# Routed expert blocks: rows gathered ahead on signals of their own, and the router weights' products moved between blocks

## The chip, the cores and the metric

The kernel runs on one NeuronCore of a Trainium2 chip. The metric is the device time of one execution in microseconds, median of several.

## What is computed

A pre-norm decoder of four layers, L0 to L3, on x of 8 batches x 256 positions x 128 features in float32. Each layer adds an attention, a cross attention with a context, and a feed-forward part. The change touches the feed-forward parts of layers L2 and L3, which route every token to two of eight experts:

```python
# L3; L2 is the same with a softmax ahead of the choice and gelu in place of relu
logits = flat_x @ W_router + b_router
top_vals, top_idx = jax.lax.top_k(logits, TOP_K)            # TOP_K = 2, NUM_EXPERTS = 8
router_weights = jax.nn.softmax(sparse_logits, axis=-1)
for e in range(NUM_EXPERTS):
    h = jax.nn.relu(flat_x @ W1[e] + b1[e])                  # 128 -> 512
    y = h @ W2[e] + b2[e]                                    # 512 -> 128
    final_output = final_output + y * w[:, None]             # w: the token's weight for e, 0 if not chosen
```

Since the weights w multiply y, the part of b2 is a product of its own: router weights (tokens x 8) times b2 (8 x 128).

## The kernel before

**Streams and stages.** The 8 batches are split over two streams, 0 and 1, of four batches each (`ITEMS` = 4). Each stream walks through twelve stages: L0a, L0x, L0f, L1a, L1x, L1f, L2a, L2x, L2f, L3a, L3x, L3f (attention, cross attention, feed-forward of a layer). Beside its main walk each stream has a second one, "ahead", in which the norm and the projections of a coming item are made. Every engine has its program written as generators, one per walk, and `alternate` (L2863) takes steps from the four walks by a table of numbers, `TURNS`: each character is how many steps the next walk takes. So the order on every engine is fixed when the program is built, and an engine that waits holds back the other stream's work behind it.

**A routed stage (L2f, L3f).** In the walk ahead (`route_ahead`, L1228, L2104, L2474) each of the stream's four items is normalised and routed, and GpSimd scatters its rows (128 features, two numbers more) into `sorted_x` in DRAM, sorted by expert. Then the stream computes 23 blocks of 128 rows: 8 first blocks, one per expert (`E`), whose weights lie in SBUF, and 15 further ones (`MORE`), block q of which can belong to any expert, so its 512 KB of weights and its 65 KB of rows are fetched at an address that is read from a list. A block n on TensorE is `turn` (one transposition of its rows, L1284), `up` (4 products 128x128x128 into PSUM), `down` (4 products); the order is up(n), turn(n+1), down(n-1). VectorE copies the transposed rows (L2245) and the result y (L2256), ScalarE makes the activations (L1445), GpSimd writes y to `back` in DRAM by an indirect DMA (L2498) of two y buffers in turn. At the end SyncE fetches `back` (into `got`, which lies in kz), and VectorE adds it to x with the router weights (`place_w`, L1779).

**The fetches.** SyncE issues them in `sorted_experts` (L2789), all at L2600. After y of block n = q+4 it fetches weights and rows of further block q, one after the other on the same signal `lanes[q % 4]`; `turn` of that block waits for both:

```python
p.wait_ge(s.lanes[q % 4], lane_base(w, q % 4) + 32 * (q // 4 + 1))
```

The rows have 8 buffers (`block_rows`, in skew_room), the weights 4 (`block_w`, in P and kz).

**The router weights' products.** After the last block TensorE turns the router weights w into wT (two lots of 4 transpositions, L1326), ScalarE copies them to SBUF (in skew_room), TensorE multiplies wT by b2 (two lots of 4), and VectorE adds the results to x, all behind the blocks.

**What follows L2f.** The walk ahead makes the front of L3a (`front_rope`): norm of x (a power on GpSimd, L2432), transposition (L692), q, k, v, a second power on GpSimd (L2571), rotation, transposition (L1373), then two trips through DRAM (`stacks`) before the first scores `qs,kz` of L3a. GpSimd also clears kz for it (L2516).

## Time and profile before

| | |
|---|---|
| median of 3 runs | 2138.96 us (2137.08 to 2145.56) |
| the profiled execution | 2136.79 us, its span 2135.0 us |
| PE (TensorE) busy | 1742.4 us (82%) |
| DVE (VectorE) busy | 1441.7 us (68%) |
| ACT (ScalarE) busy | 1048.8 us (49%) |
| POOL (GpSimd) busy | 459.0 us (21%) |

### The profile page before, as it was taken

To read this page: it belongs to the slowest core of one execution; us is meant where nothing else is said; L and a number is where in the kernel's file an instruction comes from. 1 tells how busy PE (TensorE), PEld (TensorE's weight loads), DVE (VectorE), ACT (ScalarE), POOL (GpSimd) and SP (SyncE) were. 2 spreads that over 40 slices of the span, in tenths; PEclk is the share of its full clock that TensorE was granted. 3 is DMA by queue.
4 is the path that set the end of the run, shared out by engine and by line. 5 is a ranking of instruction groups with operands and counts; after the bars stand their busy time and mean duration, and the time that the engine had idled before them with its cause. 6 is when DMAs were issued, how large, how long until landed. Compare 5 with 4: busy or idle time off the path is not lost.

```text
span 2135.0 us, 39853 instructions
## 1 busy us (share of the span) xinstructions
PE 1742.4 (82%) x14536; PEld 1353.6 (63%) x14536; DVE 1441.7 (68%) x4894; ACT 1048.8 (49%) x2588; POOL 459.0 (21%) x448
## 2 busy tenths in 40 slices
PE   6588899999999387788899788899886957877687
PEld 5455686666676265455788576777655945655587
DVE  6679713777777496697887867777775356748744
ACT  3267524666666366576432355455433525642253
POOL 3300100000000200000355500000155454403543
PEclk9889999999999698899999899899987978996698
DMA  4143292000000778788200233322204734331257
GB/s 175 44 107 101 83 341 69 1 1 1 1 1 1 197 214 253 210 228 234 102 1 1 69 78 88 91 73 72 69 22 132 232 111 104 100 132 41 92 177 239
DMA packets 210603, 228.95 MB, mean 107 GB/s; under 512 B 15508, under 2 KB 178732, under 8 KB 209768
## 3 DMA queue, kind: packets, MB, share of 16 engines
q1 hardware_dynamic: 205416, 216.10, 34.9%
q0 software_dynamic: 4992, 10.30, 1.4%
q8 instruction: 116, 1.90, 0.4%
q14 instruction: 79, 0.65, 0.1%
HBM read 130.96 MB, written 94.98 MB: 106 GB/s over the span
## 4 chain that ended last, share of the span: by engine, by line
PE 47%; DVE 26%; DMA 11%; ACT 5%; POOL 5%; issue 4%; SPq 3%; DVEq 0%; ACTq 0%
PE banks L688 41%; DMA skew<-region 3%; ACT P L1445 3%; PE banks L1003 3%; DMA stacks<-region 3%; SPq L2600 2%; DVE P L1771 2%; POOL route L2571 2%; DVE region L1838 2%; DVE region L1771 2%; DVE P L2008 2%; DMA kz<-stacks 1%; POOL sorted L2483 1%; DMA skew_room<-sorted 1%; DVE route L1771 1%
## 5 line engine op out<-in xcount | busy, mean ns | idle before, releaser
L2432 POOL TENSOR_TENSOR norms<-norms,consts 128x2 f32<-128x2 f32 x112 | 80.5, 719 | 1234.0 <-DVE norms L1775 1233.5
L1445 ACT ACTIVATE P<-P,negm 128x256 f32<-128x256 f32 x512 | 240.3, 498 | 127.5 <-DVE negm L2008 66.3
L1445 ACT ACTIVATE P<-banks 128x512 f32<-128x512 f32 (+2 forms) x392 | 188.2, 510 | 165.3 <-PE banks L688 162.8
L1782 DVE TENSOR_REDUCE negm<-banks 128x2 f32<-128x512 f32 (+1 forms) x264 | 150.8, 591 | 46.6 <-PE banks L688 42.9
L688 PE MATMUL banks<-kz,qs 128*128 128x256 bf16 (+1 forms) x512 | 123.5, 276 | 39.0 <-DMA kz<-stacks 22.4
L688 PE MATMUL banks<-region 128*32 128x256 f32 (+6 forms) x922 | 127.1, 370 | 26.8 <-ACT region L1445 13.1
L688 PE MATMUL banks<-xnT,region 128*128 128x256 f32 x544 | 141.8, 395 | 5.9 <-ACT xnT L1445 5.9
L1445 ACT ACTIVATE region<-banks 128x384 f32<-128x384 f32 (+3 forms) x213 | 105.0, 503 | 69.2 <-PE banks L688 51.5
L688 PE MATMUL banks<-bands,identb 128*128 128x160 bf16 (+1 forms) x768 | 138.5, 245 | 0.0
L688 PE MATMUL banks<-qs,kz 128*128 128x256 bf16 (+2 forms) x512 | 114.8, 266 | 16.6 <-ACT P L1445 9.1
L688 PE MATMUL banks<-qv,region 128*128 128x256 bf16 (+2 forms) x512 | 112.2, 262 | 14.5 <-ACT P L1445 11.4
L688 PE MATMUL banks<-kz,region 128*128 128x256 f32 x512 | 120.2, 382 | 2.5 <-DVE skew_room L1771 1.4
L688 PEld LDWEIGHTS banks<-region 128*128 128x128 f32 (+3 forms) x922 | 80.3, 163 | 57.4 <-ACT region L1445 23.1
L688 PEld LDWEIGHTS banks<-xnT,region 128*128 128x128 f32 x544 | 100.6, 196 | 22.9 <-ACT xnT L1445 8.2
L2498 POOL DMA_INDIRECT back<-mask,block_to x92 | 88.4, 961 | 103.6 <-DVE mask L2256 101.2
L2028 DVE CUSTOM_DVE_ANT_0 P<-banks,region 128x256 f32<-128x256 f32 x256 | 92.7, 419 | 25.2 <-PE banks L688 12.7
L688 PEld LDWEIGHTS banks<-kz,region 128*128 128x128 f32 x512 | 96.6, 191 | 17.5 <-DVE skew_room L1771 3.5
L688 PE MATMUL banks<-region,identb 128*128 128x256 bf16 x384 | 100.9, 290 | 0.0
L688 PE MATMUL banks<-P,region 128*32 128x256 f32 (+6 forms) x1408 | 92.0, 326 | 5.9 <-DVE P L1771 4.0
L688 PE MATMUL banks<-maskT,identb 128*128 128x256 bf16 x384 | 95.4, 280 | 0.0
L688 PE MATMUL banks<-region,qv 128*128 128x256 bf16 (+2 forms) x384 | 81.6, 272 | 16.6 <-ACT region L1445 6.8
L1771 DVE TENSOR_TENSOR x<-x,banks 128x256 f32<-128x256 f32 (+1 forms) x112 | 43.8, 403 | 74.3 <-PE banks L688 73.6
(288 smaller groups left out, 4510.1 us busy)
## 6 DMA issues: line engine op xcount, KB each, us to landing
stacks<-region SPq DMA_DIRECT2D x178, 192.0 KB, 3.0
sorted<-qs SPq DMA_DIRECT2D x4, 4160.0 KB
skew<-region SPq DMA_DIRECT2D x64, 256.0 KB
qs<-stacks SPq DMA_DIRECT2D x24, 408.0 KB
kz<-stacks SPq DMA_DIRECT2D x48, 192.0 KB
skew<-region SPq DMA_DIRECT2D x64, 128.0 KB
skew_room<-skew SPq DMA_DIRECT2D x32, 256.0 KB
P<-skew SPq DMA_DIRECT2D x32, 256.0 KB, 4.1
```

The source lines that it names most:

```text
L688: return p.e.matmul(o, lhsT, rhs, start=start, stop=stop)
L1003: i = p.e.transpose(s.T[:, k * S + t * 128:k * S + (t + 1) * 128], s.P[:, n // 2 % 2, n % 2, t, k * 128:(k + 1) * 128], ident)
L1445: return a.e.activation(o, i, f, **kw)
L1771: return v.e.tensor_tensor(o, a, b, op)
L1782: return v.e.tensor_reduce(o, a, AX, op, negate=negate)
L1838: step(v.e.tensor_copy(dst, t.unsqueeze(1).to_broadcast([128, dst.shape[1], S])))
L2008: m = v.e.tensor_tensor_reduce(Pq[:, t, :], bank[:, t * S:(t + 1) * S], addend(t), -1.0, 3.0e38, ALU.add, ALU.min, s.negm[:, t, i:i + 1])
L2028: m = v.e.tensor_tensor_reduce(Pq[:, t, :], s.bank[par][:, t * S:(t + 1) * S], rel[:, h, 128 - 128 * t:128 - 128 * t + S], -1.0, 3.0e38, A ...
L2432: g.e.tensor_tensor(room[:, :, 0], room[:, :, 0], pows[:, :], ALU.pow).then_inc(done, 1)
L2498: g.e.indirect_dma_start(s.back[:, :], to, s.block_y[:, n % 2, :], None).then_inc(s.stored[n % 2], 16)
L2571: g.e.tensor_tensor(half, norm2, half_pow[:, :].unsqueeze(2).to_broadcast([128, TOK, n_qk]), ALU.pow).then_inc(s.rstd_ready, 1)
L2600: d.e.dma_start(dst, src).then_inc(sem, 16)
```

## The change

Of a further block, the rows get signals of their own (`rows_in`, two per stream, of which one is the older signal `m_stack`). Rows of block n are now fetched after y of block n, for all n from 0 to 14, which is 8 blocks ahead of their use and not 4; from the third on, SyncE first waits until the rows fetched two before have landed. The weights are fetched after the same y as before. `turn` waits for the rows alone, `up` for the weights. The router weights' products come in two lots within the blocks, after `down` of blocks 9 to 12 (`BIASES`), through banks T and V, and wT moves from skew_room to `s.base`. The table `TURNS` is a new one for all five engines, from its first line on.

```diff
     "tensor": (...
-        "10010022001101330031001200110023003100120032001200230011002200510034003300101003100110311002003300110030011300"
+        "10130031100600130021001300330031004200310034001300230111024100320101003200110033003110120030200100330010100300"
...
-        self.wT = skew_space[0:E, 0:B // 2 * S].rearrange("e (a c) -> e a c", a=2)
+        self.rows_in = [signal("rows_in"), self.m_stack]
+        s.wT = s.base[0:E, :]
...
     def lane_base(w, k):
-        return 32 * (PAIRS // 2) * ITEMS + w * (32 * len(range(k, MORE, 4)) + 16)
+        return 32 * (PAIRS // 2) * ITEMS + w * (16 * len(range(k, MORE, 4)) + 16)
+    def rows_before(w, q):
+        return (16 * 2 * ITEMS if q % 2 else 0) + 16 * (w * len(range(q % 2, MORE, 2)) + q // 2)
+    BIASES = [10, 12]
...
 # TensorE: turn, up, and the loop over blocks
-                        p.wait_ge(s.lanes[q % 4], lane_base(w, q % 4) + 32 * (q // 4 + 1))
+                        p.wait_ge(s.rows_in[q % 2], rows_before(w, q) + 16)
...
                     p.wait_ge(*turned)
+                    if n >= E:
+                        p.wait_ge(s.lanes[q % 4], lane_base(w, q % 4) + 16 * (q // 4 + 1))
...
+                def weights_turned(a):
+                    yield
+                    p.wait_ge(s.routed, ITEMS * (w + 2))
+                    p.clear(s, "T")
+                    for n in range(2 * TOK):
+                        i = p.e.transpose(s.T[0:E, n * 128:(n + 1) * 128], s.w[:, TOK * a + n // TOK, n % TOK, :], ident)
+                    i.then_inc(s.to_scalar, 1)
+                    p.fill(s, "T", s.hidden)
+                    hidden["w"] = p.free[s.n, "T"]
+                def biases(a):
+                    yield
+                    p.wait_ge(*hidden["w"])
+                    p.wait_ge(load_sem["b2"], 16)
+                    p.clear(s, "V")
+                    for n in range(2 * TOK):
+                        i = mm(s.V[:, n * D:(n + 1) * D], s.wT[:, n * 128:(n + 1) * 128], b2[0:E, :])
+                    i.then_inc(s.to_vector, 1)
+                    p.fill(s, "V", s.x_part)
...
                     if n:
                         yield from down(n - 1)
+                    if n in BIASES:
+                        yield from weights_turned(BIASES.index(n))
+                    if n - 1 in BIASES:
+                        yield from biases(BIASES.index(n - 1))
                 yield from down(BLOCKS - 1)
-                for a, (name, bank) in enumerate((("T", s.T), ("S0", s.S0))):
...
 # SyncE
+            def row(q):
+                row_of[q] = d.e.value_load(s.list[0:1, q:q + 1], min_val=0, max_val=SORTED_ROWS - 128)
             def weights(q):
-                row_of[q] = d.e.value_load(s.list[0:1, q:q + 1], min_val=0, max_val=SORTED_ROWS - 128)
...
             def rows_in(q):
-                dma(s.block_rows[:, q % 8, :], s.sorted_x[w][bass.DynSlice(row_of[q], 128), :], s.lanes[q % 4])
+                if q >= 2:
+                    d.wait_ge(s.rows_in[q % 2], rows_before(w, q))
+                dma(s.block_rows[:, q % 8, :], s.sorted_x[w][bass.DynSlice(row_of[q], 128), :], s.rows_in[q % 2])
...
-            for n in itertools.chain(range(4), range(8, MORE + 4)):
+            for n in range(MORE + 4):
                 yield
                 d.wait_ge(s.y_out, BLOCKS * w + n + 1)
-                if n < 4:
+                if n >= 8:
+                    weights(n - 4)
+                if n < MORE:
+                    if n >= 4:
+                        row(n)
                     rows_in(n)
-                else:
-                    weights(n - 4)
-                    rows_in(n - 4)
```

ScalarE's copy of wT and VectorE's additions to x move with the products (at `n in BIASES` and `n - 1 in BIASES`).

What the new table does to the order shows at three places. In the rows, a number behind a name is the stream; `skew_room` holds the rows of the blocks, `region1`, `region2`, `P`, `kz` as the first operand of a product into `banks` with no other named, or beside each other, is `up`, and a product with `OTp` or `OT` is `down`.

TensorE at the end of L2f, before: stream 0 has finished its blocks and turns its router weights; its front of L3a (`perm,xn_0`) comes when stream 1 has one `down` left.

```order
L1326 MATMUL banks_0<-perm,w_0 8x128 x8
L688 MATMUL banks_0<-b2rows,skew_room_0 128x128 x8
L1284 MATMUL banks_1<-perm,skew_room_1 128x128
L688 MATMUL banks_1<-kz_1,OTp_1 128x128 x4
L688 MATMUL banks_1<-region1,P_1 128x128 x4
L1284 MATMUL banks_1<-perm,skew_room_1 128x128
L688 MATMUL banks_1<-P_1,OT_1 128x128 x4
L688 MATMUL banks_1<-region1,kz_1 128x128 x4
L688 MATMUL banks_1<-P_1,OTp_1 128x128 x4
L692 MATMUL banks_0<-perm,xn_0 128x128 x2
L688 MATMUL banks_1<-kz_1,OTp_1 128x128 x4
L688 MATMUL banks_0<-perm,xnT_0 128x192 x2
```

The same place now, from stream 0's last `down` (the first row) on: stream 1 still turns its own first router weights within the blocks.

```order
L698 MATMUL banks_0<-kz_0,OTp_0 128x128 x4
L698 MATMUL banks_1<-region1,P_1 128x128 x4
L1294 MATMUL banks_1<-perm,skew_room_1 128x128
L698 MATMUL banks_1<-P_1,OT_1 128x128 x4
L698 MATMUL banks_1<-region1,kz_1 128x128 x4
L1294 MATMUL banks_1<-perm,skew_room_1 128x128
L698 MATMUL banks_1<-P_1,OTp_1 128x128 x4
L1328 MATMUL banks_1<-perm,w_1 8x128 x4
L698 MATMUL banks_1<-region1,kz_1 128x128 x4
```

Behind stream 0's last `down` of L2f stood 3 `up` and 5 `down` of stream 1; now 14 and 15 stand there, with stream 0's front and the first four pairs of its scores among them.

POOL at the same place, before: the stores of y (`back`), the two powers (norms, route) and the clearing of kz for stream 0.

```order
L2498 DMA back1<-mask_1,block_to_1 2176x128 x2
L2432 TENSOR_TENSOR norms_0<-norms_0,consts 128x2
L2498 DMA back1<-mask_1,block_to_1 2176x128 x2
L2516 MEMSET kz_0 128x4096
L2498 DMA back1<-mask_1,block_to_1 2176x128
L2571 TENSOR_TENSOR route_0<-route_0,consts 128x40
L2432 TENSOR_TENSOR norms_1<-norms_1,consts 128x2
```

And now:

```order
L2517 DMA back1<-mask_1,block_to_1 2176x128 x3
L2451 TENSOR_TENSOR norms_0<-norms_0,consts 128x2
L2517 DMA back1<-mask_1,block_to_1 2176x128
L2535 MEMSET kz_0 128x4096
L2590 TENSOR_TENSOR route_0<-route_0,consts 128x40
L2517 DMA back1<-mask_1,block_to_1 2176x128 x6
L2451 TENSOR_TENSOR norms_0<-norms_0,consts 128x2
L2517 DMA back1<-mask_1,block_to_1 2176x128 x2
L2590 TENSOR_TENSOR route_0<-route_0,consts 128x40
L2517 DMA back1<-mask_1,block_to_1 2176x128 x3
```

Eleven stores of stream 1 now stand behind stream 0's first long power, and three of them behind its second.

TensorE in L3f where stream 1's first block begins (the first `skew_room_1`), before:

```order
L688 MATMUL banks_0<-region2,OTp_0 128x128 x4
L688 MATMUL banks_0<-region1,P_0 128x128 x4
L1284 MATMUL banks_0<-perm,skew_room_0 128x128
L688 MATMUL banks_0<-region2,OTp_0 128x128 x4
L688 MATMUL banks_0<-region1,P_0 128x128 x4
L1284 MATMUL banks_1<-perm,skew_room_1 128x128
```

And now:

```order
L698 MATMUL banks_0<-kz_0,OT_0 128x128 x4
L1328 MATMUL banks_0<-perm,w_0 8x128 x4
L698 MATMUL banks_0<-region1,P_0 128x128 x4
L1294 MATMUL banks_0<-perm,skew_room_0 128x128
L698 MATMUL banks_0<-P_0,OTp_0 128x128 x4
L1294 MATMUL banks_1<-perm,skew_room_1 128x128
```

Stream 0 had 10 `up` and 8 `down` of its 23 behind it when stream 1 began; now it has 14 and 13, and both lots of its router weights are turned.

## Rows read from the trace of the kernel before

**Rows 1.** Windows by stage: length, busy PE, PEld, DVE, ACT, POOL, PEclk, DMA share, GB/s.
```profile
1640.00:1720.00 80.00, 77.39 (x685) 76.11 (x684) 27.27 (x118) 46.87 (x164) 38.19 (x41) 1.00 0.67 214
1720.00:1770.00 50.00, 18.41 (x114) 15.87 (x114) 34.07 (x126) 6.89 (x18) 26.71 (x11) 0.62 0.31 91
1770.00:1900.00 130.00, 107.88 (x1450) 80.60 (x1451) 77.84 (x280) 84.16 (x191) 45.80 (x14) 0.97 0.35 91
1900.00:2040.00 140.00, 91.20 (x542) 71.38 (x535) 106.80 (x494) 30.71 (x100) 53.58 (x60) 0.71 0.28 92
2040.00:2115.00 75.00, 71.81 (x631) 70.45 (x630) 25.71 (x111) 42.07 (x149) 34.63 (x37) 1.00 0.73 240
```
**Rows 2.** Timeline, TensorE, turns of two successive blocks: start us, us, instruction.
```profile
1660.72 0.27 PE L1284 MATMUL banks<-perm,skew_room 128*128 128x128 f32 x1
1662.61 0.27 PE L1284 MATMUL banks<-perm,skew_room 128*128 128x128 f32 x1
```
**Rows 3.** Waits of TensorE, 1640:1720, then 2045:2115: us, times, longest.
```profile
PE banks L1284 <- DMA skew_room<-sorted: 1.4, 2, 1.1
...
PE banks L1284 <- DMA skew_room<-sorted: 0.9, 3, 0.4
```
**Rows 4.** Rows' fetches (tile sorted), to landing, 1640:1720, then 2045:2115; weights by DMA list.
```profile
DMA to landing us min/median/max: 4.5/5.0/5.4
...
DMA to landing us min/median/max: 1.9/4.7/5.4
...
P<-in_L2f_rows SPq DMA_DIRECT2D x16, 512.0 KB, 4.6
```
**Rows 5.** Timeline, SyncE's queue in the further blocks of L2f.
```profile
1685.73 0.33 SPq L2600 DMA_DIRECT2D kz<-in_L2f_rows  x1
1686.25 0.50 SPq L2600 DMA_DIRECT2D skew_room<-sorted  x1
```
**Rows 6.** Timeline from the end of L2f's blocks to the first scores of L3a.
```profile
1717.77 1.04 PE L1326 MATMUL banks<-perm,w 128*8 128x128 f32 x8
1719.61 2.05 PE L688 MATMUL banks<-b2rows,skew_room 8*128 8x128 f32 x16 [0.80 <-ACT skew_room L1445]
...
1730.03 0.45 PE L692 MATMUL banks<-perm,xn 128*128 128x128 f32 x2 [1.64 <-DVE xn L1776]
...
1731.53 3.53 POOL L2516 MEMSET kz<- 128x4096 bf16 x1
...
1736.20 6.79 POOL L2571 TENSOR_TENSOR route<-route,consts 128x40 f32<-128x40 f32 x1
...
1748.77 1.09 PE L1373 MATMUL banks<-perm,skew_room 128*128 128x128 f32 x4 [13.51 <-DVE skew_room L2357]
...
1769.67 0.37 PE L688 MATMUL banks<-qs,kz 128*128 128x192 bf16 x1
```
**Rows 7.** Timeline of L3f as stream 1's blocks begin.
```profile
2036.08 2.05 PE L688 MATMUL banks<-region,OTp 128*128 128x128 f32 x8 [4.77 <-DVE mask L2256]
...
2041.44 0.38 PE L1284 MATMUL banks<-perm,skew_room 128*128 128x128 f32 x2
```
**Rows 8.** Timeline of the end.
```profile
2116.34 1.06 PE L688 MATMUL banks<-kz,OTp 128*128 128x128 f32 x8
2117.23 1.04 PE L1326 MATMUL banks<-perm,w 128*8 128x128 f32 x8
...
2118.20 4.33 PE L688 MATMUL banks<-b2rows,skew_room 8*128 8x128 f32 x32
2119.39 2.54 DVE L1771 TENSOR_TENSOR x<-x,banks 128x256 f32<-128x256 f32 x6 [1.67 <-PE banks L688]
2122.57 0.75 DVE L1771 TENSOR_TENSOR x<-x,banks 128x256 f32<-128x256 f32 x2 [0.65 <-PE banks L688]
2123.24 9.48 DVE L1779 SCALAR_TENSOR_TENSOR x<-kz,place_w,x 128x128 f32<-128x128 f32 x32
```
**Rows 9.** Windows where L1f gives way to L2a, columns as in rows 1.
```profile
1210.00:1220.00 10.00, 5.42 (x52) 4.35 (x50) 9.38 (x16) 2.88 (x6) 8.81 (x6) 1.00 0.26 72
1220.00:1230.00 10.00, 3.93 (x24) 2.54 (x24) 6.61 (x23) 3.25 (x5) 0.78 (x2) 0.68 0.72 172
```

More of the change, by code:

```diff
@@ L1710, in run @@
                     a.next(s.hidden)
-                for k, bank in enumerate((s.T, s.S0)):
-                    yield
-                    a.wait_ge(s.to_scalar, a.next(s.to_scalar))
-                    act(s.wT[:, k, :], bank[0:E, :]).then_inc(s.hidden, 1)
-                    a.next(s.hidden)
+                    if n in BIASES:
+                        yield
+                        a.wait_ge(s.to_scalar, a.next(s.to_scalar))
+                        act(s.wT, s.T[0:E, :]).then_inc(s.hidden, 1)
+                        a.next(s.hidden)
             return run
@@ L2266, in run @@
                             yield from y(s, n - 1)
[L2267 to L2275 removed]
+                        if n - 1 in BIASES:
+                            yield
+                            v.wait_ge(s.to_vector, v.next(s.to_vector))
+                            for a in range(2):
+                                x_n = xb(own_batches[s.n][2 * BIASES.index(n - 1) + a])
+                                i = tt(x_n, x_n, s.V[:, a * TOK * D:(a + 1) * TOK * D].rearrange("p (t d) -> p t d", t=TOK), ALU.add)
+                            i.then_inc(s.x_part, 1)
+                            v.next(s.x_part)
+                    yield from y(s, BLOCKS - 1)
                 yield
```

178 lines of the change are left out of this document (78 added, 100 removed).

## The prediction

> **What bounds the kernel now.** I read the windows by stage first, then the timeline of two blocks, then the waits within the blocks, then the timelines of the two places where the blocks end.
>
> In the blocks TensorE is the bound. It is busy for 77.39 of 80 us in L2f's stretch and 71.81 of 75 in L3f's, at a granted clock of 1.00 [rows 1], and two successive turns begin 1662.61 - 1660.72 = 1.89 us apart [rows 2]. So a block costs 1.9 us, and all that a better supply of data can win inside both stretches is their idle time, 2.6 + 3.2 = 5.8 us.
>
> The stages between the blocks are bound otherwise. From 1720 to 1770 TensorE is busy for 18.41 of 50 us, at a clock of 0.62 [rows 1]: 31.6 us are idle. That is the hole in which both streams have no blocks left while the chain to the first scores of L3a runs: the norm, a clearing of 3.53 us and a power of 6.79 us on GpSimd, a wait of 13.51 us on TensorE, the trips through DRAM, scores at 1769.67 [rows 6]. From 1900 to 2040 VectorE is the busier engine (106.80 of 140) and TensorE has 91.20 [rows 1]. So the change can be worth more than a few microseconds only if its new order places blocks of one stream over such a hole of the other.
>
> **The change part by part.** The sum is made against the profiled execution, 2136.8 us (span 2135.0 and 1.8 around it), which is 2.2 us under the median of the runs shown.
>
> *Rows on own signals, 8 blocks ahead.* Before, rows and weights of a further block were asked for four blocks ahead, in two issues 0.52 us apart on SyncE [rows 5]; rows landed 4.5 to 5.4 us after the issue in L2f and 1.9 to 5.4 in L3f, weights in 4.6 [rows 4]. TensorE waited for rows for 1.4 us in L2f's stretch and 0.9 in L3f's [rows 3]. Both go: **-2.3 us**. Ends: 0 (the weights, now waited for by `up`, are late in their place) and -5.8 (all idle time of both stretches). I take the measured waits, since they are what is removed by name. The count of issues stays 15 + 15 per stream and stage; 15 waits of `up` and 13 of SyncE are added, which cost nothing where their signal is already there. What is queued behind SyncE's new wait is rival C.
>
> *The products of the router weights.* Per stream and stage they are 8 transpositions, 1.04 us, and 8 products, 2.05 us [rows 6]: 3.1 us of TensorE, before behind the stream's last block, now between blocks 9 and 13. At the end of the kernel TensorE had 1.04 + 4.33 us of them, and VectorE's additions of 2.54 and 0.75 us ran before its 9.48 us of sums [rows 8]. Now these 3.3 us of additions are done during the blocks. I count 2.0 of the 3.3 as won, because the fetch of `back` then ends later than the additions did; stream 1's products in L3f now hold up its blocks by 3.1; in L2f I charge 1.5, half of one stream's 3.1, as the other half falls where TensorE would be idle. Stream 0's in L3f came before stream 1's blocks anyway. -2.0 + 3.1 + 1.5 = **+2.6 us**. Ends: -3.3 (all additions won, the products in idle time) and +12.4 (3.1 for each of two streams in two stages, nothing won).
>
> *Order at the end of L2f.* Stream 0 ends its blocks with 14.5 blocks of stream 1 still to come, where it had 4 (the order's 14 `up` and 15 `down` against 3 and 5). It is so 10.5 x 1.9 = 20.0 us earlier against the end of the blocks, and those blocks lie over the hole. Against it: GpSimd now has eleven stores of y behind stream 0's power. Behind the clearing and that power, 3.53 + 6.79 = 10.3 us [rows 6], the stores stand still, and with two y buffers, 2 x 1.9 = 3.8 us, stream 1's blocks stop for 6.5 us. Stream 0 gains 20.0 and stream 1 loses 6.5; both share all engines in L3a, so I take the mean of the two, (20.0 - 6.5) / 2 = **-6.8 us**. Ends: 0 (what stream 0 gains is lost while it waits for stream 1 in the fixed order) and -20.0.
>
> *Order in L3f.* Stream 1's first block stands at 2041.44, behind an `up` of stream 0 that waited 4.77 us for VectorE [rows 7], with 9 blocks of stream 0 done (10 `up`, 8 `down`). Now 13.5 are done (14 and 13), so 4.5 more blocks have gone into the stretch in which DVE bounds and TensorE is idle for 48.8 us: 4.5 x 1.9 = **-8.6 us** off what is left behind it. Ends: 0 and -20 (both streams' fronts gain too). I take the blocks' own time as TensorE has room for them; -20 would need more blocks than those moved.
>
> *The rest of the new table.* All stages before L2f are re-laid as well. Where L1f gives way to L2a, TensorE is busy for 5.42 and 3.93 of two times 10 us [rows 9], so 10.65 us are idle; such a seam can be filled or doubled. I take **0**, ends -10.7 and +10.7: stream 1 now runs closer behind stream 0 there, which can go either way.
>
> Sum: -2.3 + 2.6 - 6.8 - 8.6 + 0 = -15.1, so 2136.8 - 15.1 = 2121.7, **2122 us**.
>
> **The rivals.**
>
> *A, fuller cover.* The hole is filled for all 20.0 us and stream 1 does not stop, as its y could be stored before GpSimd's power begins: -2.3 + 2.6 - 20.0 - 8.6 = -28.3, 2108.5 us; with the seams' -10.7 too, 2098. For it: 31.6 us of idle time are there to be filled [rows 1]. Against it: the eleven stores behind the power. Chance 0.18.
>
> *B, given back.* The engines' orders are fixed, so TensorE can stand at an instruction of stream 0's front (13.51 us for VectorE's `skew_room`, [rows 6]) with stream 1's blocks ready behind it, or stand at stream 0's blocks in L3f behind VectorE's routing of stream 1, as in the 4.77 us of [rows 7]. Then the two terms of the order are 0 and only -2.3 + 2.6 are left: 2137 us, no change. That the change doesn't do what it says comes to the same, for the waits that it removes are 2.3 us in all. Chance 0.25.
>
> *C, slower.* SyncE's new wait for the rows fetched two before stands ahead of all that is queued behind it, the next weights first. Rows land 5.0 us (median) after their issue in L2f [rows 4], and two blocks last 3.8 us, so where one stream runs alone each wait can hold SyncE for 1.2 us. The weights are asked for about three blocks, 5.7 us, ahead of `up`, and land in 4.6; the slack is 1.1 us, so it decides as soon as the delay is more than that, and then it adds up from block to block. Price: 7 further blocks (8 to 14) x 1.2 us x 2 stages = 16.8 us, with the orders' gains lost as in B: 2154 us. Against it: with the streams in turn two blocks of one last 7.6 us, longer than any landing of [rows 4]. Chance 0.12.
>
> The Trainium skill, "DMA: Bandwidth & Descriptors", section "Anatomy of one DMA — SWDGE (gpsimd) path", states that a DMA engine waits on no semaphore, and that the sequencer that issues a transfer waits ahead of it. By that rule everything behind SyncE's new wait stands still, which speaks for C; the trace of before has no such wait to test it. The same section gives 2.0 us plus the bytes over 436 GB/s for a transfer of GpSimd's path, as an estimate 2.15 us for 65 KB; if that held for SyncE's rows, no wait of C would ever be met, and the time would be that of the forecast. The rows agree with it at their minimum alone, 1.9 us in L3f [rows 4]; the measured medians of 4.7 and 5.0 decide, and C keeps its chance.
>
> **How the numbers follow.** The forecast gets 0.45, A 0.18, B 0.25, C 0.12. The forecast is likeliest because both its large terms are blocks counted in the order times a measured 1.9 us, laid over idle time that the windows show, with a cost taken off for GpSimd. The range reaches down to A with the seams (2098) and up to B with most of the seams' loss (2137 + 9 = 2146); C lies above it, and some of A below. About 0.5% (10.7 us) is what a measurement of this kernel can tell from no change: faster means under 2128. The forecast's cases end under that in 9 of 10 (0.40), all of A do (0.18): 0.58. Within it are B's 0.25 and 0.04 of the forecast's, 0.29; above it C's 0.12 and 0.01 of seams that double, 0.13.
>
> **What would show it.** In the profile after: no wait of TensorE's turns for `skew_room<-sorted` worth naming, and none in its place of `up` for the weights; that is the first term. The b2 products beside `up` at full rate, and less time from the last `down` to the last sum than now, are the second. Idle time of TensorE between the end of L2f's blocks and L3a's scores of some 12 us or more below 31.6 is the third, and a wait of stream 1's y copies or `down` for GpSimd's stores behind the power is its cost. In L3f, stream 1's first block should begin with 13 blocks of stream 0 done and no wait of 4.77 us ahead of it. The prediction is wrong if TensorE stands still at stream 0's front with stream 1's blocks behind it (B), if SyncE's queue shows waits for `skew_room<-sorted` followed by `up` waiting for weights (C), or if most of the difference arises before 1600 us, where I count nothing.

## The result and the profile after

The changed kernel takes 2131.36 us in the median of 20 runs (2123.78 to 2139.61), the kernel before 2137.87 us on the same chips (20 runs, 2131.98 to 2145.56). The ratio is 0.9968, with a 95% interval of 0.9956 to 0.9981: 0.3% or 6.5 us faster, clear of nothing, and less than half of the 15.1 us that were forecast. A second comparison, of a copy of the changed kernel, gave 0.9974 (0.9959 to 0.9988). The profiled execution took 2129.78 us, with a span of 2128.0 us against 2135.0 before.

The first reading is by stage. The columns are those of [rows 1]; I laid the windows from the first block of L2f on so that they begin as far behind it as those of [rows 1] do, which is 7 us earlier on the clock. The second row is the routing ahead of L2f, and the last is the whole stretch in which L2f's blocks run.

```profile
350.00:690.00 340.00, 322.70 (x2228) 236.13 (x2227) 254.73 (x1009) 221.76 (x684) 6.56 (x8) 0.99 0.00 1
...
1590.00:1625.00 35.00, 8.00 (x79) 6.17 (x79) 24.78 (x131) 3.19 (x7) 18.47 (x16) 0.50 0.28 97
...
1633.00:1713.00 80.00, 74.56 (x614) 71.96 (x613) 32.62 (x135) 41.46 (x141) 37.67 (x37) 0.94 0.59 179
1713.00:1763.00 50.00, 36.01 (x350) 31.62 (x350) 27.58 (x108) 22.59 (x62) 24.61 (x15) 0.93 0.51 154
1763.00:1893.00 130.00, 95.91 (x1153) 71.65 (x1153) 82.35 (x304) 68.80 (x156) 50.78 (x17) 0.88 0.35 90
1893.00:2033.00 140.00, 96.11 (x727) 77.41 (x725) 102.23 (x477) 42.23 (x132) 54.17 (x61) 0.77 0.30 98
2033.00:2108.00 75.00, 72.24 (x601) 70.09 (x602) 27.00 (x114) 38.84 (x135) 31.12 (x33) 0.96 0.73 223
...
1619.40:1752.60 133.20, 113.98 (x930) 108.42 (x930) 61.79 (x260) 62.89 (x204) 69.08 (x55) 0.90 0.57 176
```

The same windows of the kernel before, where [rows 1] do not have them:

```profile
350.00:690.00 340.00, 315.53 (x2147) 228.58 (x2146) 246.48 (x981) 221.22 (x677) 8.20 (x9) 1.00 0.00 1
...
1590.00:1625.00 35.00, 16.25 (x168) 9.93 (x167) 21.25 (x114) 8.48 (x16) 20.64 (x17) 0.73 0.17 49
...
1626.10:1731.80 105.70, 97.56 (x811) 95.39 (x812) 45.02 (x194) 53.69 (x187) 51.06 (x52) 0.93 0.65 207
```

Three things are to be seen. The hole behind L2f's blocks is filled as the order promised: TensorE is busy for 36.01 of 50 us where it had 18.41, so its idle time fell from 31.6 to 14.0 us. But in the 130 us behind it TensorE gets through 1153 instructions where it did 1450 [rows 1]: what was won by filling the hole is missing one window later. And far ahead of the routed stages, from 350 to 690 us, where I had counted nothing, TensorE is busy for 7.2 us more.

The second reading is by milestones: the first and last block of each stream, from VectorE's copies of the turned rows (`region<-banks`) and of the results (`mask<-banks`). After:

```profile
1619.42 0.28 DVE L2264 COPY region<-banks 128x128 f32<-128x128 f32 x1
...
1691.99 0.29 DVE L2275 COPY mask<-banks 128x128 f32<-128x128 f32 x1 [0.60 <-PE banks L698]
...
1752.28 0.28 DVE L2275 COPY mask<-banks 128x128 f32<-128x128 f32 x1
...
1987.14 0.28 DVE L2264 COPY region<-banks 128x128 f32<-128x128 f32 x1
...
2042.83 0.29 DVE L2264 COPY region<-banks 128x128 f32<-128x128 f32 x1 [0.27 <-PE banks L1294]
...
2112.13 0.29 DVE L2275 COPY mask<-banks 128x128 f32<-128x128 f32 x1 [1.31 <-PE banks L698]
```

Before:

```profile
1626.13 0.28 DVE L2245 COPY region<-banks 128x128 f32<-128x128 f32 x1
...
1716.08 0.29 DVE L2256 COPY mask<-banks 128x128 f32<-128x128 f32 x1 [1.50 <-PE banks L688]
...
1731.49 0.29 DVE L2256 COPY mask<-banks 128x128 f32<-128x128 f32 x1
...
2005.07 0.28 DVE L2245 COPY region<-banks 128x128 f32<-128x128 f32 x1
...
2041.75 0.29 DVE L2245 COPY region<-banks 128x128 f32<-128x128 f32 x1 [0.71 <-PE banks L1284]
...
2117.43 0.29 DVE L2256 COPY mask<-banks 128x128 f32<-128x128 f32 x1 [1.47 <-PE banks L688]
```

Read from top to bottom: L2f's first block (of stream 1), last y of stream 0, last y of stream 1, first block of L3f of stream 0, then of stream 1, last y of all. The first block of L2f comes 6.7 us earlier; the end of the span 7.0. So **in these two profiles nearly the whole gain was made before the routed blocks begin**, and from there on the two kernels take 508.8 and 508.5 us. Within that part much moved. Counted from L2f's first block, stream 0's y ended 17.3 us earlier (90.2 to 72.9) and stream 1's 27.5 later (105.6 to 133.1); L3f began 11.2 earlier for stream 0 (378.9 to 367.7) but 7.8 later for stream 1 (415.6 to 423.4); stream 1's blocks then took 6.4 less (76.0 to 69.6) and the tail 1.7 less (17.3 to 15.6).

The waits of TensorE in the blocks (us, times, longest), from 1633 to 1713, then for stream 1's last blocks (1692.3 to 1752.6), then from 2038 to 2108:

```profile
PE banks L698 <- DMA kz<-in_L2f_rows: 0.3, 1, 0.3
...
PE banks L1392 <- DVE skew_room L2376: 4.0, 1, 4.0
PE banks L698 <- DMA kz<-in_L2f_rows: 3.6, 2, 2.0
...
PE banks L1294 <- DMA skew_room<-sorted: 0.2, 1, 0.2
PE banks L698 <- DMA kz<-in_L3f_rows: 0.5, 1, 0.5
PE banks L698 <- DMA P<-in_L3f_rows: 0.4, 1, 0.4
```

Of the waits for rows of [rows 3], 1.4 and 0.9 us, 0.2 us are left. `up` now waits for weights, 0.3 and 0.9 us in the stretches of [rows 3], but 3.6 us among stream 1's last blocks.

The timeline of TensorE and GpSimd there (start, us, instruction) shows what stands between those blocks:

```profile
1708.27 3.53 POOL L2535 MEMSET kz<- 128x4096 bf16 x1
...
1711.75 6.78 POOL L2590 TENSOR_TENSOR route<-route,consts 128x40 f32<-128x40 f32 x1
...
1717.84 1.06 PE L698 MATMUL banks<-region,P 128*128 128x128 f32 x8
...
1718.72 1.03 POOL L2517 DMA_INDIRECT back<-mask,block_to  x1 [0.19 <-issue]
...
1722.97 1.09 PE L1392 MATMUL banks<-perm,skew_room 128*128 128x128 f32 x4 [3.97 <-DVE skew_room L2376]
1723.85 1.92 PE L698 MATMUL banks<-kz,OTp 128*128 128x128 f32 x8
1725.56 1.91 PE L698 MATMUL banks<-region,P 128*128 128x128 f32 x8
1727.48 1.81 PE L698 MATMUL banks<-P,OTp 128*128 128x128 f32 x8
1729.13 1.06 PE L698 MATMUL banks<-region,kz 128*128 128x128 f32 x8
...
1744.90 0.25 PE L698 MATMUL banks<-qs,kz 128*128 128x192 bf16 x1
```

GpSimd's store of y stands behind the clearing and the power, as I had said, and TensorE stands for 3.97 us at stream 0's front while blocks of stream 1 are behind it. But it is not the stores that stop it: it waits for VectorE's rotation in stream 0's front, which follows the power's end at 1718.53. VectorE's copies of y waited for stores as follows, from 1670 to 1765 us:

```profile
DVE mask L2275 <- DMA back<-mask,block_to: 7.5, 6, 1.8
```

The first scores come at 1744.90, 125.5 us behind L2f's first block, where it was 143.5: 18.0 us earlier, of 20.0 reckoned.

L3f shortly before stream 1's blocks begin, and the end, in the timeline:

```profile
2033.91 2.04 PE L698 MATMUL banks<-b2rows,region 8*128 8x128 f32 x8 [5.10 <-DVE mask L2275]
...
2116.13 9.49 DVE L1798 SCALAR_TENSOR_TENSOR x<-kz,place_w,x 128x128 f32<-128x128 f32 x32 [3.71 <-DMA kz<-back]
```

The wait for VectorE ahead of stream 1's first block did not go: 4.77 us at an `up` [rows 7] became 5.10 us at the b2 products. At the end VectorE's additions are gone from between the last y and its sums [rows 8], and what it waits for is now the fetch of `back`, 3.71 us.

### The profile page after: what moved, and what is told of

It reads as the page before. It is cut to its first block, busy times and chain, and to the rows that moved or that the text cites. A ratio compares the mean times of both kernels' runs of the same rounds, so it can differ in the third digit from the quotient of the medians.

```text
span 2128.0 us, 39922 instructions
## 1 busy us (share of the span) xinstructions
PE 1741.0 (82%) x14536; PEld 1349.9 (63%) x14536; DVE 1432.0 (67%) x4894; ACT 1046.0 (49%) x2588; POOL 458.9 (22%) x448
## 4 chain that ended last, share of the span: by engine, by line
PE 44%; DVE 26%; DMA 14%; POOL 6%; ACT 5%; issue 4%; SPq 2%; DVEq 0%; ACTq 0%
PE banks L698 38%; DMA stacks<-region 4%; PE banks L1013 3%; DVE P L1790 2%; ACT P L1464 2%; POOL route L2590 2%; SPq L2619 2%; DMA skew<-region 2%; DVE region L1857 2%; DVE region L1790 2%; DVE negm L1801 2%; POOL sorted L2502 2%; DMA back<-mask,block_to 2%; DVE P L2027 2%; DMA skew_room<-skew 2%
## 5 line engine op out<-in xcount | busy, mean ns | idle before, releaser
L698 PE MATMUL banks<-kz,qs 128*128 128x256 bf16 (+1 forms) x512 | 125.6, 281 | 46.8 <-DMA kz<-stacks 18.2
L1464 ACT ACTIVATE region<-banks 128x384 f32<-128x384 f32 (+4 forms) x221 | 109.9, 505 | 85.7 <-PE banks L698 54.4
L698 PE MATMUL banks<-xnT,region 128*128 128x256 f32 x544 | 140.5, 393 | 11.2 <-ACT xnT L1464 9.0
L698 PE MATMUL banks<-bands,identb 128*128 128x160 bf16 (+1 forms) x768 | 142.9, 249 | 0.0
L698 PE MATMUL banks<-region 64*128 64x256 f32 (+6 forms) x922 | 126.8, 360 | 14.6 <-ACT region L1464 8.0
L698 PEld LDWEIGHTS banks<-kz,qs 128*128 128x128 bf16 x512 | 52.6, 103 | 73.0 <-DVE negm L2027 25.4
L1105 PE MATMUL banks<-perm,P 128*128 128x128 f32 x512 | 84.7, 295 | 11.6 <-DVE region L2097 6.7
```

The source lines that it names most:

```text
L698: return p.e.matmul(o, lhsT, rhs, start=start, stop=stop)
L1105: m = p.e.transpose(s.T[:, k * S + t * 128:k * S + (t + 1) * 128], s.P[:, i % 2, 0, t, k * 128:(k + 1) * 128], ident)
L1464: return a.e.activation(o, i, f, **kw)
```

## The experiments

After such a result the theories were: **E**, the gain is made by the new order of the early stages and the routed part nets nothing; **R**, the routed part gains as forecast and the early stages give some of it back. Later ones are named where they come up.

Most experiments rewrite the table alone. A piece is one step of a walk; `old` and `new` are the two kernels' lists of pieces on each engine. Two orders are joined at a piece so that each engine first takes what stands ahead of it in the one, then all others in the order of the other:

```python
def joined(a, b, at):
    head = {e: set(a[e][:a[e].index(at[e])]) for e in a}
    return {e: [k for k in a[e] if k in head[e]]
             + [k for k in b[e] if k not in head[e]] for e in a}
```

Pieces that only one of the codes has (the products' new places, the fetches of rows 4 to 7) go beside their neighbours in their own walk. "Routed part" is the time from L2f's first block to the end, 508.8 us before and 508.5 after; of routed parts with the same order and code, profiles differ by up to 2.7 us. The time up to L2f differs by far more from one profile to the next: 1619.4 to 1628.5 us in the ten profiles here with the new order up to there, mean 1622.9, and 1626.1 and 1635.8 us in the two with the old one (before and code_only). So the 6.7 us of the two profiles above is no measure by itself, and the experiments are read by medians and by routed parts.

### Code and order apart

**order_only** is the kernel before with the new table, **code_only** the changed kernel with the old one.

```diff
-TURNS = table(old)      # order_only, in before's code
+TURNS = table(new)
-TURNS = table(new)      # code_only, in the changed code
+TURNS = table(old)
```

> The kernel before (rows with the weights on one signal, the router weights' products behind the last block) in the new order throughout. If the order is all that counts (E and P alike): 0.997, within 3 us of the changed kernel, since my terms for rows and products are -2.3 and +2.6. If one stream alone can't be fed without the earlier rows: TensorE waits for skew_room from sorted by over 10 us in L2f and the ratio is 1.000 or more.

Measured: 1.0169 (1.0147 to 1.0192), 2176.12 us, routed part 551.4. The first case of the expectation missed, the second came true. The waits of TensorE, from 1620 to 1800 and from 2000 to 2180 us, tell why:

```profile
PE banks L1284 <- DMA skew_room<-sorted: 26.2, 15, 3.7
...
PE banks L1284 <- DMA skew_room<-sorted: 17.1, 9, 2.7
```

Where the new order lets one stream run alone, rows that are asked for four blocks ahead come late, and each `turn` stands for them: 43 us in all.

> The changed kernel in the old order throughout; the products' pieces stand just ahead of the stream's next piece. By the terms of the prediction +0.3 us, ratio 1.000; E and P agree. If rows and products were the gain: 0.997. If SyncE's new wait delays what is behind it (rival C): over 1.003, with TensorE waiting for weights.

Measured: 1.0054 (1.0036 to 1.0072), 2150.57 us, routed part 517.8. In the old order the new code costs 9.0 us of routed part. TensorE shows no wait for weights in it, so this is not rival C, and 7.7 of the 9.0 us are there by stream 1's last y of L2f. So code and order belong together: with the old code the new order costs 43 us of routed part, with the new code it wins the 9.0 back.

### The place of the gain: early stages or routed part

**early_order** has before's code with the new order for all stages ahead of L2f and L2f's routing, **late_only** the changed code with the old order there.

```diff
-TURNS = table(old)      # early_order, in before's code
+TURNS = table({e: [k for k in new[e] if ahead_of_L2f(k)]
+                + [k for k in old[e] if not ahead_of_L2f(k)] for e in old})
-TURNS = table(new)      # late_only, in the changed code: old and new exchanged
+TURNS = table({e: [k for k in old[e] if ahead_of_L2f(k)]
+                + [k for k in new[e] if not ahead_of_L2f(k)] for e in old})
```

> The kernel before, with the new order for everything ahead of the routed blocks of L2f and the old order, rows and products from there on. Theory E (the whole gain of some 6.5 us arises ahead of L2f, where I counted 0): ratio 0.997, about 2131 us, and in the trace L2f begins some 6.7 us earlier than before. Theory P (as predicted, the gain comes from L2f on): 1.000. Theory L (the early order wins more and the routed part loses): under 0.995.

> The changed kernel, with the old order for everything ahead of the routed blocks of L2f. Theory E: ratio 1.000, and from L2f's start to the end it takes as long as before, within 2 us. Theory P: 0.997 or less, the time from L2f's start to the end shorter by 6 to 15 us. Theory L: over 1.002.

Measured: 1.0018 (1.0001 to 1.0034), 2144.48 us, and 1.0028 (1.0011 to 1.0044), 2148.4 us. Neither part carried the gain, and both fell between the theories, for the cut itself costs: the streams stand otherwise to each other where the orders meet. In early_order TensorE waits there for VectorE (waits from 1620 to 1800 us):

```profile
PE banks L688 <- DVE region L2245: 12.2, 3, 11.5
```

The routed parts begin behind the seam, and they answer: 507.4 us for the old and 507.2 for the new one. That speaks for E, but the sum did not come out. So the cut was moved to a place where the orders lie close, stream 0's last items of L2x.

```diff
-TURNS = table(old)      # early2, in before's code
+TURNS = table(joined(new, old, "stream 0, L2x, fourth item"))
-TURNS = table(new)      # late2, in the changed code
+TURNS = table(joined(old, new, "stream 0, L2x, third item"))
```

> The kernel before, with the new order up to the third of stream 0's four items of L2x and the old order from the fourth on, where both orders stand within a few pieces of each other, so that this seam costs nothing. Theory E (the order ahead of L2f gains 6 to 7 us, the routed part nets nothing): ratio 0.997; stream 1's first block of L2f some 7 us earlier than before, and from there to the end as long as before. Theory P (the gain lies behind L2f's start): 1.000.

> The changed kernel, with the old order up to the second item of L2x and the new one behind. Theory E: ratio 1.000, from stream 1's first block of L2f to the end within 2 us of before (508.9 us there). Theory P: 0.997 or less.

Measured: early2 0.9952 (0.9934 to 0.997), 2128.47 us; late2 1.0065 (1.0045 to 1.0084), 2153.05 us. The kernel before, with nothing but the new order of the early stages, is as fast as the changed one; its routed part is 507.6 us. late2 lost some 12 us at its seam, where stream 0's second and third additions to x of L2x lie 58.6 us apart and before 46.4, and its routed part is 509.7. early2 and the changed kernel were timed again side by side, with nothing changed:

```diff
 # early2_again, after_again: no edit
```

> early2 once more (old routed part, new order up to L2x): 0.9952 as in its first runs if it beats the changed kernel, 0.997 if the two are equal; from L2f's start to the end 507.6 us within 2.

> The changed kernel once more, on the same chip as the others: ratio 0.997, from L2f's start to the end 508.5 us within 2.

Measured: early2_again 0.997 (0.9958 to 0.9983), 2134.31 us; after_again 0.9974 (0.9959 to 0.9988), 2134.03 us. They agree, with routed parts of 508.2 and 507.6 us. In all, six profiles with the old order and the old code there have 506.1 to 508.8 us (before, early_order, early2 twice, and the next two), and four with the new order and the new code 507.2 to 509.7 (after, its copy, late_only, late2). So E holds by the medians and the routed parts, and R falls. The start of L2f's blocks alone would not show it: early2's two profiles have 1617.0 and 1627.7 us there.

### Which early stages

**to_L1a** keeps the new order to the end of L1a, **L1x_L2x** has it only from L1x to the third item of L2x. Both are before's code.

```diff
-TURNS = table(old)      # to_L1a
+TURNS = table(joined(new, old, "stream 0, L1x, first item"))
-TURNS = table(old)      # L1x_L2x
+TURNS = table(joined(old, early2, "stream 0, L1x, first item"))
```

> The kernel before with the new order up to the end of L1a and the old one from L1x on; both orders have issued the same pieces at that point on every engine. Theory E1 (the early gain arises in L0 to L1a, where the profiles of the new order are 8 to 15 us ahead when L1x begins, and part of it is lost again between L2a and the first block of L2f): ratio 0.993 to 0.996, L1x's first sums 8 us or more sooner than before. Theory E2 (it arises where L1f gives way to L2a, my idle 10.65 us): 1.000.

> The kernel before with the new order from L1x to the third item of L2x alone, the old one ahead of it and behind. E1: 1.000 to 1.003. E2: 0.997 or less.

Measured: to_L1a 0.9927 (0.9906 to 0.9948), 2122.07 us against 2137.53; L1x_L2x 1.0024 (1.0009 to 1.0038), 2141.99 us. The new order gains in L0 and L1a, 15.5 us by the medians, and gives a good part back in L1x to L2x. **to_L1a beats both kernels**, with none of the change's code; it was not timed beside the changed one, but its interval against the kernel before (0.9906 to 0.9948) lies below both of that one's. Its window, to be held against those of 350 to 690 us above:

```profile
350.00:690.00 340.00, 322.70 (x2231) 236.34 (x2230) 255.14 (x1010) 221.58 (x684) 7.66 (x8) 0.99 0.00 1
```

The last additions to x of L1a, of stream 1 and stream 0, in the timeline of VectorE, before:

```profile
684.83 0.41 DVE L1771 TENSOR_TENSOR x<-x,banks 128x256 f32<-128x256 f32 x1
...
703.85 0.42 DVE L1771 TENSOR_TENSOR x<-x,banks 128x256 f32<-128x256 f32 x1 [2.45 <-PE banks L688]
```

and in to_L1a:

```profile
686.74 0.42 DVE L1770 TENSOR_TENSOR x<-x,banks 128x256 f32<-128x256 f32 x1 [0.47 <-PE banks L687]
...
690.55 0.42 DVE L1770 TENSOR_TENSOR x<-x,banks 128x256 f32<-128x256 f32 x1
```

The new order makes the two streams end L1a 3.8 us apart where they were 19.0 apart, and the later one ends 13.3 us sooner; of that TensorE's busier window has 7.2. This is no accident of one profile: the later addition stands at 688.2 to 695.1 us in all fifteen profiles with the new order there, and at 702.3 to 704.8 in the five with the old one. About the same 13 us stand at every later milestone of to_L1a, the first of them stream 0's first addition in L1x (817.2 to 804.3 us), L2f's first block (1626.1 to 1613.3) and the end (span 2135.0 to 2121.3).

Where the new order gives it back can be read from the same additions, as the mean of both streams against the kernel before. The changed kernel is 17.2 us ahead at the end of L2a and 8.5 at the third item of L2x; L1x_L2x goes from 8.0 ahead to 3.3 behind over the same stretch. In all fifteen profiles with the new order there the stretch costs 8.4 to 11.4 us more than before, and in three with the old one (to_L1a, code_only, late_only) 1.5 to 3.1. In early2, which has the old order from the next item on, the lead then stays: 9.4 at the third item, 9.1 at L2f's first block. The changed kernel brings the last item of L2x forward (22 us ahead for both streams), but more of the routing then stands behind it, with TensorE busy for 8.00 of 35 us at a granted clock of 0.50 where it had been 16.25 at 0.73, and 6.7 us are left at L2f's first block.

### Rows and products

The rows' part alone: **early_rows** is early2 with rows on own signals, eight blocks ahead; **new_rows** is the same code in the new order. The products stay at the end, in their old form.

```diff
-    p.wait_ge(s.lanes[q % 4], lane_base(w, q % 4) + 32 * (q // 4 + 1))
+    p.wait_ge(s.rows_in[q % 2], rows_before(w, q) + 16)
...
     p.wait_ge(*turned)
+    if n >= E:
+        p.wait_ge(s.lanes[q % 4], lane_base(w, q % 4) + 16 * (q // 4 + 1))
...
-TURNS = table(early2)   # new_rows: table(new)
+TURNS = table(early2_with_fetches_of_rows_4_to_7)
```

> The kernel early2 (old order in the routed part, products behind the last block) with the rows on own signals 8 blocks ahead. By my first term (-2.3 us): ratio 0.994 where early2 had 0.9952, and no wait of TensorE for skew_room from sorted over 0.5 us. If SyncE's new wait holds up the weights (rival C): 0.997 or more, with TensorE waiting for weights for over 3 us.

Measured: 0.9967 (0.9952 to 0.9983), 2135.45 us; routed part 511.4 against early2's 507.6. The ratio cannot tell it from early2, the profile can: L2f's blocks end 4.1 us sooner, but L3f's first block of stream 0 comes no sooner and that of stream 1 5.3 us later. SyncE's queue and TensorE where stream 1's blocks begin, and the longest of SyncE's waits there (2000 to 2050 us):

```profile
2009.53 27.05 SPq L2607 DMA_DIRECT2D skew_room<-sorted  x9
...
2040.70 0.49 PE L1288 MATMUL banks<-perm,skew_room 128*128 128x128 f32 x2 [5.11 <-DMA skew_room<-sorted]
...
SPq L2607 <- DVE mask L2263: 25.1, 7, 10.8
```

SyncE works through eight fetches of stream 0's rows, which wait for stream 0's y (VectorE's copies into `mask`), and stream 1's first rows are asked for only behind them, at 2036.19. That resembles my rival C, 5.1 us at one place and not at each block, but the wait is the older one for y, ahead of four more fetches, and not the new one for rows fetched two before. Of that one the changed kernel shows nothing: none of SyncE's waits of 1600 to 2130 us there is for `skew_room<-sorted`. The Trainium skill, "DMA: Bandwidth & Descriptors", section "Anatomy of one DMA — SWDGE (gpsimd) path", has it that a DMA engine waits on no semaphore and that the issuing sequencer does the waiting; the 5.11 us agree with that.

> The kernel before in the new order, with the rows on own signals 8 blocks ahead, and the products behind the last block in their old form (two banks at a time). Against order_only (551.4 us from L2f's start to the end) it gives what the rows are worth in the new order: some 26 us by the run with late rows (534.6 against 508.5), so 525. Against the changed kernel it gives what the products' place is worth: 16 us if moving them lets stream 0's front start sooner, as in prod_end (531.1); 508 to 511 if prod_end lost its time by its form alone.

Measured: 1.002 (1.0007 to 1.0033), 2144.05 us, routed part 522.4, against 551.4 without the rows' part. In the new order it is worth 29.0 us. **rows_late** undoes just the distance in the changed kernel:

```diff
+                if n < 4:
+                    rows_in(n)
                 if n >= 8:
+                    row(n - 4)
                     weights(n - 4)
-                if n < MORE:
-                    if n >= 4:
-                        row(n)
-                    rows_in(n)
+                    rows_in(n - 4)
```

> The changed kernel in its own order, its rows still on signals of their own, but asked for four blocks ahead, right behind the weights, as before. If the new order lives from the lead of 8 blocks: TensorE waits for skew_room from sorted for 40 us or so in L2f and L3f (43.3 in the new order with the old fetches), ratio 1.012 or more. If what cost 36 us there were the products behind the blocks, and own signals are enough: 0.997.

Measured: 1.0125 (1.0103 to 1.0147), 2164.87 us, routed part 534.6, which is 26.1 us more. Its waits from 1620 to 1800 and from 2000 to 2180 us:

```profile
PE banks L1294 <- DMA skew_room<-sorted: 19.4, 12, 3.7
...
PE banks L1294 <- DMA skew_room<-sorted: 10.9, 7, 2.4
```

So it is the distance that counts, not the signals alone; and six blocks are enough (**rows_six**):

```diff
-                if n < MORE:
-                    if n >= 4:
-                        row(n)
+                if n < 4:
                     rows_in(n)
+                elif 6 <= n < MORE + 2:
+                    row(n - 2)
+                    rows_in(n - 2)
```

> The changed kernel with further rows asked for six blocks ahead in place of eight. Six blocks of one stream alone last 11 us and rows landed within 5.4: if the landing is all that the lead has to cover, 0.997 as the changed kernel and waits for skew_room from sorted under 3 us. If the queue of SyncE makes them later than that: 1.002 or more, with waits of 10 us.

Measured: 0.995 (0.9933 to 0.9967), 2132.17 us against 2142.44, routed part 507.8.

**prod_end** leaves the rows and moves the products behind the last block again, one lot after the other through T and V, on all three engines that take part:

```diff
-                    if n in BIASES:
-                        yield from weights_turned(BIASES.index(n))
-                    if n - 1 in BIASES:
-                        yield from biases(BIASES.index(n - 1))
                 yield from down(BLOCKS - 1)
+                for a in range(2):
+                    yield from weights_turned(a)
+                    yield from biases(a)
```

> The changed kernel in its own order, with the router weights' products behind the last block again. By my second term (+2.6 us for moving them) 2.6 us less than the changed kernel: ratio 0.9955. If moving them is what lets the order win (no additions at the end, stream 0's front sooner): 0.9985 or more, with the time from the last y to the end back from 15.6 to 17.3 us.

Measured: 1.0054 (1.0038 to 1.0071), 2151.69 us, routed part 531.1. In the new order, products at the end cost 22.6 us in this form and 13.9 in the old form with more banks (new_rows, 522.4); by which wait they cost so much is not traced. In the old order the sign is the other: code_only, with the products moved, has 517.8, early_rows, without, 511.4; the two differ in the place of four fetches of rows too, so the 6.4 us are no more than about the products' price.

### Who sets the pace behind L2f

Filled idle time that wins nothing needs a reason. **S**: stream 0's front stands among stream 1's blocks and takes turns from them, so stream 1 is late; put it back and stream 1 comes sooner. **F**: the start of stream 0's front sets what follows, and each us it is put back is lost. **front4** and **front8** put the first two items of stream 0's front of L3a behind up to four and up to eight more blocks of stream 1, on all engines; **item1_back** puts back only the second item, behind stream 1's last block, and sets stream 1's last `down` ahead of stream 0's first scores.

```diff
-TURNS = table(new)      # front4, front8: N = 4, 8
+TURNS = table(put_back(new, "stream 0, front of L3a, items 0 and 1",
+                       behind="stream 1, block of L2f it followed, + N"))
-TURNS = table(new)      # item1_back
+TURNS = table(put_back(new, "stream 0, front of L3a, item 1",
+                       behind="stream 1, last block of L2f"))
```

> The changed kernel with stream 0's front of L3a (items 0 and 1, on all five engines) put behind up to four more blocks of stream 1 of L2f. Theory S (what cancels the gain is stream 1's delay by that front): stream 1's blocks of L2f take 5 us or more less than 133.1, from L2f's start to the end 3 to 7 us less than 508.5, ratio 0.994 to 0.996. Theory M (both streams count alike, stream 0 loses what stream 1 wins): 0.997. Theory F (the lead of stream 0 is what the order lives from): 1.000 or more.

> The same with up to eight more blocks of stream 1 ahead of stream 0's front (all of it still ahead of stream 1's last two). S: stream 1's blocks take 120 us or less, ratio 0.994 or less. M: 0.997. F: over 1.002, since stream 0's first scores come some 10 us later.

Measured: 1.0009 (0.9991 to 1.0028), 2145.01 us, and 1.0036 (1.0017 to 1.0055), 2149.92 us; routed parts 515.5 and 526.0, so 7.0 and 17.5 us more. Stream 1's last y came no sooner: 136.4 and 145.8 us behind L2f's first block, against 133.1. Its last blocks stand behind stream 0's first scores in the order, and TensorE waits for the front that was put back. Waits of front8 from 1620 to 1800 us:

```profile
PE banks L1391 <- DVE skew_room L2375: 16.0, 3, 12.8
...
PE banks L701 <- DVE region L1794: 11.4, 1, 11.4
```

> The changed kernel with stream 0's front of the second item of L3a behind stream 1's last block of L2f on TensorE, VectorE, ScalarE and GpSimd, and stream 1's last product ahead of stream 0's first scores; stream 0's first front and first scores stay where they are. Theory S2 (stream 1 reaches L3f some 290 us after its last y, so its last y decides): its blocks end 4 us or more sooner than 133.1 us from L2f's start, L3f starts sooner than 423.4, from L2f's start to the end 3 to 6 us less than 508.5. Theory F2 (the start of stream 0's fronts decides): stream 1's blocks end sooner all the same, but the end comes no sooner or later, 508 to 515 us.

Measured: 1.0035 (1.0023 to 1.0047), 2147.2 us, routed part 523.0. Here stream 1's y did end 3.3 us sooner (129.8), and it was of no use: the first block of L3f of stream 0 came 14.5 us later (382.2), that of stream 1 14.2. This run is no clean test of the second item alone, as stream 0's first scores, which were to stay, came 9.6 us later too (135.1). S falls in all three runs as far as they can test it, and F fits: where stream 0's first scores came 8.8 and 18.2 us later (front4, front8), the routed part grew by 7.0 and 17.5. No run lets stream 1 come sooner without putting stream 0 back, so what stream 1's delay costs alone is not shown.

## Why the prediction was wrong

The direction was right and the time lies in the range, but the gain was less than half the forecast, and it came from elsewhere: the routed part, which was to win 15.1 us, won 0.3, and the 6.5 us came from stages that I had put at nothing. So the right direction was luck. By the steps:

*The rest of the new table*: "I take **0**". Counted to L2f's first block it gave 6.7 us in the profiles, and early2 shows with the old code that it is the whole of the gain; inside it are some 15 us won up to L1a (to_L1a) and a part of them given back behind it. I had looked at one seam, L1f to L2a, where 10.65 us are idle [rows 9]. There the lead of the changed kernel, as the mean of both streams, falls from 19.2 us at L1f's last addition to 16.0 at L2a's first. I had named this as what would make the prediction wrong, most of the difference arising before 1600 us, and it did. What I could have read is that before, the two streams end L1a 19 us apart.

*The two terms of the order*, -6.8 and -8.6, were to be most of the gain, and they are the step that failed. Together with the code's terms, -2.3 and +2.6, the forecast for the routed part was -15.1; it was -0.3. The mechanisms are there. Stream 0 ended sooner, its scores came 18.0 us earlier (20.0), the hole has 17.6 us less idle time (at least 12 named), and stream 1 reached L3f with more blocks of stream 0 done, so that its last stretch took 6.4 us less (76.0 to 69.6; five other profiles of the old order and code have 73.3 to 73.6, and four of the new, this one among them, 68.2 to 70.3, so some 4 us is nearer). That -8.6 + 3.1 - 0.9 of rows make just 6.4 is luck. What failed is the adding. Each term moves work across a boundary and was taken as won, but stream 1's blocks that fill the hole are work that stream 1 had behind it before. I sized stream 1's loss at 6.5 us, by GpSimd's stores, which held VectorE for no more than 1.8 us at once; its blocks ended 27.5 us later. Up to its last y TensorE's busy time rose from 97.56 to 113.98 us, with pieces of stream 0's front among the blocks now, and its idle time from 8.1 to 19.2. And the lead of stream 0 was counted twice, once as earlier scores in L2f and once as blocks done in L3f; by milestones it is 11.2 us earlier for stream 0, 19.0 more between the streams' first blocks of L3f (36.7 to 55.7, 37 to 42 us in every kernel with the old order of that part, 55 to 58 in every one with the new), then 6.4 and 1.7 less. That is -0.3.

*Rows*, -2.3: the waits went as said, and `up` got small ones in their place. As a price it belongs to the order: in the old order +3.8 us of routed part (early_rows against early2), in the new one -29.0 (new_rows against order_only). *Products*, +2.6: about +6 in the old order, -13.9 at least in the new one; the end of -3.3 that I gave was far too near. The 2.0 us at the end were right (1.7). I had priced both edits on the kernel before, where hardly anything waits for them. In the new order TensorE waits for rows wherever one stream runs alone, 43 us in order_only. Together the code is worth 42.9 us in the new order (551.4 to 508.5) and costs 9.0 in the old one.

*Rival B*, no change, is what the routed part did, though not by its mechanism alone: TensorE did stand at stream 0's front with blocks behind it, for 3.97 us, and again behind VectorE in L3f for 5.10. *Rival C* did not come about: SyncE's new wait shows no time in the changed kernel, and the 5.1 us of early_rows are those of an older wait. *Rival A* took the filled hole as won, which it was not.

Two things stay open. Why the order of L0 to L1a levels the streams is not traced to single pieces, nor why the first three items of L2x take 8.4 to 11.4 us longer in the new order than before. The losses at the seams of early_order, late_only and late2 are costs of my cuts and say nothing of the change.

## What to carry to other kernels

In a fixed order, work that fills a hole is a gain only if the stream that it is taken from has nothing due behind it: follow both streams to their next common milestone before adding, and count a lead once. Where a change lays the whole order anew, compare the milestones of every stage and how far the streams lie apart, not only the stages that it is named for. An edit to supply is priced in the order that it comes with: the same rows cost 3.8 us in one order and won 29.0 in the other.

## What the hardware showed beside that

The wait of 3.97 us in the midst of L2f's blocks cost more than itself. The window right behind it:

```profile
1723.00:1729.00 6.00, 6.00 (x29) 6.00 (x30) 3.62 (x11) 1.53 (x5) 1.92 (x2) 0.50 0.49 132
```

For 6 us TensorE is fully busy at a granted clock of 0.50, the level of 1.2 GHz, and eight products take 1.92, 1.91 and 1.81 us where they take 1.06 just before the wait and again from 1729.13 on. So three groups of products cost 2.5 us more, on top of the 3.97 us.
